# Self-attention row maxima: one matmul over a zero-padded tile and four row copies in place of four matmuls and one copy

## The chip, the cores and the metric

One NeuronCore of a Trainium2 chip runs the whole program. The metric is the device time of one execution in microseconds; the numbers given for the kernel before are from three runs. The profile and the trace are of one further execution of the same program, recorded by the hardware profiler.

## The reference

A decoder block with layer norms ahead of each part, on `x` of shape (4, 512, 128): self-attention, cross-attention over a short context, and a mixture of eight experts with two chosen per token. Only the self-attention is touched by the change:

```python
xq = jnp.einsum('bsh,oh->bso', x, wq)          # x is layer-normed, 4 x 512 x 128
xk = jnp.einsum('bsh,oh->bso', x, wk)
xv = jnp.einsum('bsh,oh->bso', x, wv)
xq = xq.reshape(bsz, N_HEADS, seqlen, HEAD_DIM)   # 16 heads of 64, a plain reshape
...
scores = jnp.einsum('bhid,bhjd->bhij', xq, xk) * SCALE
scores = jax.nn.softmax(scores, axis=-1)
out = jnp.einsum('bhij,bhjd->bhid', scores, xv)
```

Because the reshape does not transpose, one head holds 32 tokens with 16 positions each: 512 positions of 64 features. There are 4 x 16 = 64 such heads, and each has a softmax over 512 x 512 scores.

## The kernel before, in words

The three layers run one after the other; self-attention takes the first 575 us or so. It works on 8 parts of 256 tokens, each with 8 heads (HG = 8) of 512 positions (POS). A head is done in 4 blocks of 128 positions (KB = 4), so a part has 32 steps `k`. Parts 1 to 6 run in a hardware loop whose body holds two parts; part 0 and part 7 stand outside it. Each engine has its own instruction stream, written out by hand, and the streams meet at semaphores.

What is done for one head:

- TensorE computes the scores of each block of 128 queries against the 512 keys (`scores`, L537, fp32r), 11 steps ahead. VectorE reduces them to the negated maximum of each query (`maximum`, L402). The result is one column of 128 partitions for each block, four columns a head, in `neg_max` (four slots, used in turn).
- The maxima are needed as a row along the queries. `turn_maxima` (L540 to L547) does this on TensorE at the end of the step with k % 4 == 3: for each block it takes the column, broadcast to 64 columns, as the stationary operand and the identity as the moving one, so that 64 partitions of a PSUM tile `ov` each hold the row of 128 maxima. Four matmuls fill 512 columns. ScalarE then copies partition 0 of this tile, 512 columns, to partition 0 of `q_lo` (`max_row`, L351, at the start of the step with k % 4 == 0) and signals `max_rows_ready`.
- TensorE computes the transposed scores of each block of keys (`scores_t_of`, three steps ahead) in two matmuls: keys by queries (L578), and then a second one (L582) whose stationary operand `keys_ones` holds ones and the high part of the keys and whose moving operand `q_lo` holds the row of maxima in partition 0 and the low part of the queries. For the first block of a head this second matmul waits for `max_rows_ready`. The step is k % 4 == 1.
- ScalarE takes the exponential (L330), POOL adds up the four blocks (L286, L289), TensorE multiplies by the values (L558, fp32) and by ones for the totals (L565, fp32) into `ov`, and VectorE divides (L428 to L439). The two slots of `ov` are shared by the output of one head and the turned maxima of the next but one.

Beside this run the jobs of the next part, by the table `JOBS`: the sixteen query and key projections (`qk`, L511 to L513, evacuated by ScalarE in L319 and VectorE in L414 and L417) at steps 3 to 18, the values (`v`, L521, evacuated in L323) at steps 19, 22, 26 and 31, the token transpose at step 1 and the output projection of the part before at step 2. In ScalarE's stream, `max_row` of a step comes first, then the exponential, then the copy of the keys (L358, at k % 4 == 1), then the evacuation of the step's job. So the row copy of step 4 stands behind the evacuation of the job of step 3, and so on.

At the start POOL clears `q_lo`, sets `keys_ones` and `ones` (L269 to L271), and the engines wait for `ones_ready` to reach 4. After that POOL subtracts six pieces of the weights (L239).

Of the kernel before, what the change touches and what calls it, by code (L numbers as in the profile page):

```python
# [5 lines left out]
F32 = mybir.dt.float32  # L6
F32R = mybir.dt.float32r
U32 = mybir.dt.uint32
BF16 = mybir.dt.bfloat16
ALU = mybir.AluOpType  # L10
ACT = mybir.ActivationFunctionType
AX = mybir.AxisListType

P = 128
# [6 lines left out]
C, DH = 16, 64  # L21
GT = 32
# [4 lines left out]
KB = POS // P  # L27
# [130 lines left out]
def self_attention(nc, sb, psum, sem, t):  # L158
# [18 lines left out]
    ones = sb("ones", [P, DH], F32)  # L177
    ident_r = sb("ident_r", [P, P], F32R)
    attn = sb("attn", [P, C // 2, PT], F32)
    neg_max = sb("neg_max", [P, 4, KB], F32R)  # L180
    turned, inv_sum = sb("turned", [P, HALF], F32), sb("inv_sum", [P, HALF // 32], F32)
    moments, rstd = sb("moments", [P, NT, 2], F32), sb("rstd", [P, 2, NT], F32)

# [6 lines left out]
    sc = psum("scores", [P, 2, POS], F32)  # L190
    st = psum("scoresT", [P, 2, POS], F32)
    ov = psum("out_and_sum", [P, 2, POS], F32)
# [6 lines left out]
    w_hi_ready, w_ready, w_rest_ready, ones_ready = sem("w_hi_ready"), sem("w_ready"), sem("w_rest_ready"), sem("ones_ready")  # L199
# [5 lines left out]
    max_turned, max_rows_ready = sem("max_turned"), sem("max_rows_ready")  # L205
# [44 lines left out]
    with nc.Block() as block:  # L250
# [15 lines left out]
        @block.gpsimd  # L266
        def _(pool):
            for s in range(2):
                pool.memset(q_lo[s][:].bitcast(F32), 0.0).then_inc(ones_ready, 1)  # L269
            pool.memset(keys_ones[:].bitcast(F32), 1.0).then_inc(ones_ready, 1)  # L270
            pool.memset(ones[:], 1.0).then_inc(ones_ready, 1)  # L271

            def whole_tokens(target):
                pool.wait_ge(xT_ready, target + 1)
                pool.tensor_tensor(x_part[:], xT_hi[:].bitcast(F32), xT_lo[:].bitcast(F32), ALU.add)\
                    .then_inc(x_part_ready, 1)

            def sum_probs(m, g, ml):

                b, total = ml % KB, p_sum[:, ml // KB % 2, :]  # L280
                if b == 0:
                    return
                pool.wait_ge(p_ready, m + 1)
                if b == 1:
                    wait_for(pool, ov_full, g - 1)
                    pool.tensor_tensor(total, probs[:, (ml - 1) % PB, :], probs[:, ml % PB, :], ALU.add).then_inc(sum_step, 1)  # L286
                else:
                    pool.wait_ge(sum_step, g * (KB - 2) + b - 1)
                    pool.tensor_tensor(total, total, probs[:, ml % PB, :], ALU.add)\  # L289
                        .then_inc(p_sum_ready if b == KB - 1 else sum_step, 1)  # L290

            def steps(part, slot, has_before, has_next):
                for k in range(STEPS):
                    ahead = k + LAG_ST
                    if has_next or ahead < STEPS:
                        sum_probs(part * STEPS + ahead, part * HG + ahead // KB, ahead)
                    if k == 6 and has_next:
                        whole_tokens(part + 1)

            weights_low(pool, range(2, len(WEIGHT_PIECES)))  # L300
            whole_tokens(0)
            for m in range(LAG_ST):
                sum_probs(m, m // KB, m)
            for_parts(pool, steps)

        @block.scalar
        def _(act):
            root(act, work, root_wanted, root_ready)
            act.wait_ge(w_loaded, 48)
            for w, cs in WEIGHT_PIECES:  # L310
                act.activation(w_hi[:, w, cs], twice(w_raw[:, w, cs]), ACT.Copy).then_inc(w_hi_ready, 1)

            def evacuate(job, slot, part):
                (kind, i), bank = job, bank_of(job, part)
                if kind == "xt":
                    act.activation(xT_hi[:], bank[:, 0:PT], ACT.Copy).then_inc(xT_hi_ready, 1)
                elif kind == "qk":

                    act.activation(qk[slot][:, :, :, i, :], bank.rearrange("p (w g t) -> p w g t", w=2, g=HG),  # L319
                                   ACT.Copy).then_inc(hi_ready, 1)  # L320
                elif kind == "v":
                    wait_for(act, ov_full, part * HG + 2 * i + 2 if not isinstance(part, int) or part >= 0 else 0)
                    act.activation(vals[:, 2 * i:2 * i + 2, :, :], bank.rearrange("p (g b d) -> p g b d", g=2, b=KB),  # L323
                                   ACT.Copy).then_inc(v_ready, 1)

            def exponentials(m, ml, g):

                act.wait_ge(st_full, m + 1)
                wait_for(act, ov_full, g - 1)
                act.activation(probs[:, ml % PB, :], st[:, ml % 2, :], ACT.Exp, scale=DH ** -0.5).then_inc(p_ready, 1)  # L330

            def steps(part, slot, has_before, has_next):
                jobs = jobs_of(has_before, has_next)
                for k in range(STEPS):
                    if k % KB == 0 and (k > 0 or has_before) and (has_next or k // KB + 1 < HG):
                        max_row(part * HG + k // KB + 1, k // KB + 1, slot)
                    if has_next or k + LAG_ST < STEPS:
                        ahead = k + LAG_ST
                        exponentials(part * STEPS + ahead, ahead, part * HG + ahead // KB)
                    if k % KB == 1 and (has_next or k + 2 * KB < STEPS):  # L340
                        ahead = k // KB + 2
                        high_keys(part * HG + ahead, ahead, part + ahead // HG, slot)
                    if k in jobs and jobs[k][0] != "wo":
                        act.wait_ge(job_full, jobs_before(part) + FIRST_JOBS.index(jobs[k]) + 1)
                        evacuate(jobs[k], 1 - slot, part)

            def max_row(g, gl, slot):

                act.wait_ge(max_turned, g + 1)
                row = q_lo[slot if gl < HG else 1 - slot][0:1, gl % HG].rearrange("p c t -> p (c t)")  # L350
                act.activation(row, ov[0:1, (gl + 1) % 2, :], ACT.Copy).then_inc(max_rows_ready, 1)  # L351

            def high_keys(g, gl, own_part, slot):


                s = slot if gl < HG else 1 - slot
                act.wait_ge(hi_ready, (own_part + 1) * C)
                act.activation(keys_ones[DH:P, gl % 2, :], qk[s][0:DH, 1, gl % HG].rearrange("p c t -> p (c t)"),  # L358
                               ACT.Copy).then_inc(keys_ones_ready, 1)

            def first(job):
                act.wait_ge(job_full, FIRST_JOBS.index(job) + 1)
                evacuate(job, 0, -1)

            for job in FIRST_JOBS:
                if job[0] != "v":
                    first(job)
            act.activation(ident_r[:], ident[:], ACT.Copy).then_inc(ident_ready, 1)
            act.wait_ge(ones_ready, 4)
            for g in range(2):  # L370
                high_keys(g, g, 0, 0)
            for kind, i in START:
                if kind == "v":
                    first((kind, i))
                elif kind == "turn":
                    max_row(i, i, 0)
                elif kind == "st":
                    exponentials(i, i, i // KB)
            for_parts(act, steps)
            root(act, t["work2"], root_wanted, root_ready, EARLY_TILES, 2)  # L380

        @block.vector
        def _(dve):
# [15 lines left out]

            def maximum(m, ml):  # L400
                dve.wait_ge(sc_full, m + 1)
                dve.tensor_reduce(neg_max[:, ml // KB % 4, ml % KB:ml % KB + 1], sc[:, ml % 2, :], AX.X, ALU.max,  # L402
                                  negate=True).then_inc(max_ready, 1)

            def rest(job, slot, part):
# [61 lines left out]
                        if k < FIRST_MEANS + MEANS_EARLY:  # L467
                            chain.link(dve.bn_stats(t["stats2"][:, k - FIRST_MEANS, :], x[:, k - FIRST_MEANS, :]))

            dve.wait_ge(ones_ready, 4)  # L470
            for job in FIRST_JOBS:
                if job[0] != "v":
                    rest(job, 0, -1)
# [14 lines left out]
        def _(pe):  # L488
# [51 lines left out]
            def turn_maxima(g, gl):  # L540

                pe.wait_ge(max_ready, (g + 1) * KB)
                wait_for(pe, attn_ready, g - 2)
                for b in range(KB):
                    last = pe.matmul(ov[0:DH, (gl + 1) % 2, b * P:(b + 1) * P],
                                     neg_max[:, gl % 4, b:b + 1].broadcast_to([P, DH]), ident_r[:], start=True, stop=True)
                last.then_inc(max_turned, 1)  # L547

            def weighted(g, gl, half, has_next):

# [60 lines left out]

                    project(job, 0, (qk_ready, job[1] - 3) if job[0] == "qk" else None, -1)
            pe.wait_ge(qk_ready, C)
            pe.wait_ge(ones_ready, 4)
            pe.wait_ge(ident_ready, 1)
            pe.wait_ge(wv_loaded, 32)
            for kind, i in START:
# [843 lines left out]
```

## Time and profile before

| | |
|---|---|
| median of 3 runs | 919.63 us (917.85 to 922.47) |
| profiled execution | 925.08 us, its span 923.3 us |
| TensorE busy | 862.1 us, 93% |
| VectorE busy | 599.8 us, 65% |
| ScalarE busy | 447.0 us, 48% |
| POOL busy | 365.5 us, 40% |
| mean granted TensorE clock | 0.955 of full speed |

The engines are written PE (TensorE matmul), PEld (TensorE weight load, overlaps PE), DVE (VectorE), ACT (ScalarE) and POOL. Matmul records are pipelined: one that starts while another is under way overlaps it, and a record that starts together with its own weight load includes the time of that load. The profile is of one execution; its span runs from the first to the last instruction.

### The profile page before, as it was taken

How to read it: one execution, taken by the hardware profiler on the slowest of the kernel's cores; microseconds unless marked ns; L12 is line 12 of the kernel's file. 1: busy time of each engine (PE TensorE's matmuls, PEld its weight loads, DVE VectorE, ACT ScalarE, POOL GpSimd, SP SyncE). 2: the span in 40 equal slices, each digit the busy share in tenths (PEclk: the TensorE clock that was granted, in tenths of full speed). 3: DMA queues.
4: the chain of work that ended last, by engine and by line, in shares of the span. 5: the costliest groups of instructions: out<-in, count | busy, mean ns of one | idle time of the engine just before them, and what ended most of it. 6: DMA issues, size and time to landing. Idle time of an engine off the chain costs nothing. (4 is left out here: it accounts for less than half of the span.)

```text
span 923.3 us, 16502 instructions
## 1 busy us (share of the span) xinstructions
PE 862.1 (93%) x5460; PEld 620.1 (67%) x5460; DVE 599.8 (65%) x1388; ACT 447.0 (48%) x803; POOL 365.5 (40%) x303
## 2 busy tenths in 40 slices
PE   3999999999899999899999998699999479999998
PEld 3676676676576676576676665567666368888887
DVE  4777677587477677567677585745886575555554
ACT  3765565465355555456555564335455452323222
POOL 7154444444344444444444465527676240000000
PEclk9999999999899999899999999569999669999999
DMA  4000000000000000000000100900000000000000
GB/s 140 1 2 1 2 1 1 2 1 1 3 2 1 2 1 1 3 2 1 2 1 1 41 1 13 252 1 1 1 0 1 1 0 1 12 0 11 0 11 11
DMA packets 17719, 12.17 MB, mean 13 GB/s; under 512 B 9440, under 2 KB 16864, under 8 KB 17520
## 3 DMA queue, kind: packets, MB, share of 16 engines
q1 hardware_dynamic: 17648, 11.24, 4.3%
q8 instruction: 43, 0.70, 0.3%
q14 instruction: 28, 0.23, 0.1%
HBM read 10.19 MB, written 1.05 MB: 12 GB/s over the span
## 5 line engine op out<-in xcount | busy, mean ns | idle before, releaser
L289 POOL TENSOR_TENSOR p_sum<-p_sum,probs 128x512 f32<-128x512 f32 x128 | 163.4, 1276 | 167.1 <-ACT probs L330 164.7
L402 DVE TENSOR_REDUCE neg_max<-scores 128x1 fp32r<-128x512 f32 x256 | 175.2, 686 | 68.9 <-PE scores L537 65.8
L330 ACT ACTIVATE probs<-scoresT 128x512 f32<-128x512 f32 x256 | 150.5, 589 | 55.0 <-PE scoresT L582 49.5
L558 PE MATMUL out_and_sum<-probs,vals_self 128*64 128x256 f32 x1024 | 140.3, 396 | 0.0
L286 POOL TENSOR_TENSOR p_sum<-probs 128x512 f32<-128x512 f32 x64 | 81.9, 1280 | 128.8 <-ACT probs L330 128.8
L319 ACT ACTIVATE qk<-projected 128x512 fp32r<-128x512 f32 x120 | 71.0, 592 | 98.9 <-PE projected L513 98.1
L578 PE MATMUL scoresT<-qk 128*128 128x512 f32 x256 | 110.9, 433 | 6.1 <-issue 6.1
L558 PEld LDWEIGHTS out_and_sum<-probs,vals_self 128*64 128x64 f32 x1024 | 62.8, 137 | 65.2 <-issue 34.6
L582 PE MATMUL scoresT<-q_lo,keys_ones 128*128 128x512 f32 x256 | 103.8, 405 | 0.7
L537 PE MATMUL scores<-qk 128*128 128x512 f32 x256 | 102.1, 400 | 2.1 <-DVE qk L417 1.5
L1213 ACT ACTIVATE gate<-g 128x512 f32<-128x512 f32 x72 | 42.9, 597 | 118.1 <-PE u L1334 118.0
L1288 DVE TENSOR_TENSOR hidden<-gate,u 128x512 f32<-128x512 f32 x72 | 49.3, 687 | 76.9 <-ACT gate L1213 76.7
L414 DVE TENSOR_TENSOR q_lo<-projected,qk 64x256 fp32r<-64x256 f32 x120 | 51.3, 428 | 50.0 <-ACT qk L319 47.4
L1345 PEld LDWEIGHTS y<-down,hidden 128*128 128x128 f32 x576 | 74.5, 192 | 9.7 <-issue 4.4
L1345 PE MATMUL y<-down,hidden 128*128 128x128 f32 x576 | 75.1, 276 | 4.0 <-DVE hidden L1288 4.0
L511 PE MATMUL projected<-xT_hi,wqk_hi 128*128 128x256 f32 x240 | 72.6, 303 | 2.4 <-DVE xT_lo L411 2.4
L820 POOL TENSOR_TENSOR e_lo<-e,e_hi 128x512 fp32r<-128x512 f32 (+1 forms) x40 | 52.1, 1302 | 55.0 <-ACT e_hi L894 54.9
L578 PEld LDWEIGHTS scoresT<-qk 128*128 128x128 f32 x256 | 49.1, 192 | 31.6 <-issue 28.5
L513 PE MATMUL projected<-xT_hi,wqk_lo 128*128 128x256 f32 x240 | 68.2, 284 | 0.0
L512 PE MATMUL projected<-xT_lo,wqk_hi 128*128 128x256 f32 x240 | 68.1, 284 | 0.0
L511 PEld LDWEIGHTS projected<-xT_hi,wqk_hi 128*128 128x128 f32 x240 | 45.8, 191 | 18.1 <-issue 10.8
L537 PEld LDWEIGHTS scores<-qk 128*128 128x128 f32 x256 | 48.7, 191 | 13.7 <-DVE neg_max L402 2.0
(204 smaller groups left out, 1603.2 us busy)
## 6 DMA issues: line engine op xcount, KB each, us to landing
ctx_rep<-in_ctxT SPq DMA_DIRECT2D x4, 616.0 KB, 7.7
up<-in_up SPq DMA_DIRECT2D x2, 1024.0 KB, 6.8
x_res<-in_x SPq DMA_DIRECT2D x4, 256.0 KB, 3.5
down<-in_down SPq DMA_DIRECT2D x1, 1024.0 KB, 8.9
out<-x_res SPq DMA_DIRECT2D x4, 256.0 KB, 2.3
attn<-in_wqT SPq DMA_DIRECT2D x1, 512.0 KB, 4.9
attn<-in_wkT SPq DMA_DIRECT2D x1, 512.0 KB, 6.9
wvT<-in_wvT SPq DMA_DIRECT2D x1, 512.0 KB, 7.0
```

The source lines that it names most:

```text
L286: pool.tensor_tensor(total, probs[:, (ml - 1) % PB, :], probs[:, ml % PB, :], ALU.add).then_inc(sum_step, 1)
L289: pool.tensor_tensor(total, total, probs[:, ml % PB, :], ALU.add)\
L319: act.activation(qk[slot][:, :, :, i, :], bank.rearrange("p (w g t) -> p w g t", w=2, g=HG), ACT.Copy).then_inc(hi_ready, 1)
L330: act.activation(probs[:, ml % PB, :], st[:, ml % 2, :], ACT.Exp, scale=DH ** -0.5).then_inc(p_ready, 1)
L402: dve.tensor_reduce(neg_max[:, ml // KB % 4, ml % KB:ml % KB + 1], sc[:, ml % 2, :], AX.X, ALU.max, negate=True).then_inc(max_ready, 1)
L511: pe.matmul(out, hi, xT_hi[:], start=True, stop=False)
L513: last = pe.matmul(out, lo, xT_hi[:], start=False, stop=True)
L537: pe.matmul(sc[:, ml % 2, :], flat(0)[:, b * P:(b + 1) * P], flat(1), start=True, stop=True)\
L558: pe.matmul(ov[DH * odd:DH * odd + DH, gl % 2, 0:HALF], vals[:, gl, b, :], probs[:, (gl * KB + b) % PB, HALF * odd:HALF * odd + HALF], sta ...
L578: pe.matmul(out, keys, flat(0), start=True, stop=False)
L582: pe.matmul(out, keys_ones[:, k // KB % 2, b * P:(b + 1) * P], q_lo[s][:, g_of].rearrange("p c t -> p (c t)"), start=False, stop=True).the ...
L1345: last = pe.matmul(y[:, e % 2, i * D:(i + 1) * D], hidden[:, c % 3, i * P:(i + 1) * P], down[:, c, :], start=(c % 2 == 0 and i == 0), stop ...
```

## The change

`neg_max` gets 128 columns in each of its four slots instead of 4, and POOL clears the tile once at the start. The maxima of block b of a head go to column 32 b of the slot (GT = 32); the other columns stay zero. `turn_maxima` issues one matmul with the whole slot of 128 columns as the stationary operand and the identity as the moving one. Its output has the row of block b in partition 32 b, 128 columns wide. `max_row` collects the row with four copies of 1 x 128, from the partitions 0, 32, 64 and 96 to partition 0 of `q_lo`; the last one signals. The waits for `ones_ready` go from 4 to 5. One line is added ahead of `max_row`, so that L351 becomes the L353 of the kernel after.

```diff
-    neg_max = sb("neg_max", [P, 4, KB], F32R)
+    neg_max = sb("neg_max", [P, 4, P], F32R)
...
+            pool.memset(neg_max[:].bitcast(F32), 0.0).then_inc(ones_ready, 1)
...
-                act.activation(row, ov[0:1, (gl + 1) % 2, :], ACT.Copy).then_inc(max_rows_ready, 1)
+                for b in range(KB):
+                    last = act.activation(row[:, b * P:(b + 1) * P], ov[GT * b:GT * b + 1, (gl + 1) % 2, 0:P], ACT.Copy)
+                last.then_inc(max_rows_ready, 1)
...
-                dve.tensor_reduce(neg_max[:, ml // KB % 4, ml % KB:ml % KB + 1], sc[:, ml % 2, :], AX.X, ALU.max,
+                dve.tensor_reduce(neg_max[:, ml // KB % 4, ml % KB * GT:ml % KB * GT + 1], sc[:, ml % 2, :], AX.X, ALU.max,
                                   negate=True).then_inc(max_ready, 1)
...
-                for b in range(KB):
-                    last = pe.matmul(ov[0:DH, (gl + 1) % 2, b * P:(b + 1) * P],
-                                     neg_max[:, gl % 4, b:b + 1].broadcast_to([P, DH]), ident_r[:], start=True, stop=True)
-                last.then_inc(max_turned, 1)
+                pe.matmul(ov[:, (gl + 1) % 2, 0:P], neg_max[:, gl % 4, :], ident_r[:], start=True, stop=True).then_inc(max_turned, 1)
```

The waits `ones_ready, 4` of ScalarE, VectorE and TensorE become `ones_ready, 5`.

## Rows read from the trace of the kernel before

**Rows 1.** The page's totals of busy time, share of the span and instructions.

```profile
PE 862.1 (93%) x5460; PEld 620.1 (67%) x5460; DVE 599.8 (65%) x1388; ACT 447.0 (48%) x803; POOL 365.5 (40%) x303
```

**Rows 2.** Waits of PEld, 0 to 580: line, releaser, total us, times, longest.

```profile
PEld scoresT L582 <- ACT q_lo L351: 6.3, 13, 0.5
```

**Rows 3.** Instructions by source line: duration ns min/median/max, first and last start, forms.

```profile
L545 PEld LDWEIGHTS out_and_sum<-ident_r,neg_max x256: 131/135/138, 35.1 to 560.0; 128*64 128x64 f32 x128
L351 ACT ACTIVATE q_lo<-out_and_sum x64: 568/572/590, 35.7 to 560.3; 1x512 fp32r<-1x512 f32 x64
```

**Rows 4.** Timeline (start us, us, engine, line, tiles, idle before), back edge of the loop.

```profile
243.90 0.29 PEld L578 LDWEIGHTS scoresT<-qk 128*128 128x128 f32 x1 [3.46 <-issue]
```

**Rows 5.** Timeline, projection straight after a weighted-values group, PE and PEld.

```profile
204.80 0.19 PEld L511 LDWEIGHTS projected<-xT_hi,wqk_hi 128*128 128x128 f32 x1 [0.39 <-issue]
204.91 0.19 PEld L512 LDWEIGHTS projected<-xT_lo,wqk_hi 128*128 128x128 f32 x1
...
205.02 0.28 PE L512 MATMUL projected<-xT_lo,wqk_hi 128*128 128x256 f32 x1
```

**Rows 6.** Timeline, a head whose row copy stands behind a qk job.

```profile
200.55 0.31 PEld L545 LDWEIGHTS out_and_sum<-ident_r,neg_max 128*64 128x64 f32 x4 [0.38 <-issue]
...
201.01 0.28 PE L512 MATMUL projected<-xT_lo,wqk_hi 128*128 128x256 f32 x1
...
202.29 0.57 ACT L351 ACTIVATE q_lo<-out_and_sum 1x512 fp32r<-1x512 f32 x1
...
203.00 0.39 PE L578 MATMUL scoresT<-qk 128*128 128x512 f32 x1
203.00 0.19 PEld L582 LDWEIGHTS scoresT<-q_lo,keys_ones 128*128 128x128 f32 x1
...
203.23 0.39 PE L582 MATMUL scoresT<-q_lo,keys_ones 128*128 128x512 f32 x1
...
205.82 0.60 ACT L319 ACTIVATE qk<-projected 128x512 fp32r<-128x512 f32 x1 [0.88 <-PE projected L513]
```

**Rows 7.** ScalarE copies by form, then two neighbours in the timeline (cross-attention, expert weights).

```profile
L1186 ACT ACTIVATE up_hi<-up 128x512 fp32r<-128x512 f32 x9 | 5.0, 615 | 2.1 <-PEq L760 2.1
...
L841 ACT ACTIVATE xwq_hi<-early 128x128 fp32r<-128x128 f32 x1 | 0.3, 292 | 0.0
...
578.62 0.29 ACT L841 ACTIVATE xwq_hi<-early 128x128 fp32r<-128x128 f32 x1
578.83 1.21 ACT L842 ACTIVATE head_row_r<-early 16x1232 fp32r<-16x1232 f32 x1
```

**Rows 8.** Timeline, ScalarE, cross-attention: three neighbours without idle time.

```profile
695.84 0.59 ACT L874 ACTIVATE sums<-out_and_sum 64x512 f32<-64x512 f32 x1
696.45 0.59 ACT L875 ACTIVATE outs<-out_and_sum 64x512 f32<-64x512 f32 x1
696.94 0.58 ACT L893 ACTIVATE e<-scores 104x512 f32<-104x512 f32 x1
```

**Rows 9.** Timeline, a head whose row copy stands behind a v job.

```profile
219.99 0.57 ACT L351 ACTIVATE q_lo<-out_and_sum 1x512 fp32r<-1x512 f32 x1
220.17 0.40 PE L578 MATMUL scoresT<-qk 128*128 128x512 f32 x1
...
220.61 0.19 PEld L582 LDWEIGHTS scoresT<-q_lo,keys_ones 128*128 128x128 f32 x1 [0.49 <-ACT q_lo L351]
220.62 0.51 PE L582 MATMUL scoresT<-q_lo,keys_ones 128*128 128x512 f32 x1
```

**Rows 10.** Timeline, a head whose row copy stands behind no job.

```profile
227.01 0.59 ACT L351 ACTIVATE q_lo<-out_and_sum 1x512 fp32r<-1x512 f32 x1 [1.46 <-PE out_and_sum L545]
...
227.56 0.40 PE L578 MATMUL scoresT<-qk 128*128 128x512 f32 x1
227.65 0.19 PEld L582 LDWEIGHTS scoresT<-q_lo,keys_ones 128*128 128x128 f32 x1
...
227.79 0.39 PE L582 MATMUL scoresT<-q_lo,keys_ones 128*128 128x512 f32 x1
```

**Rows 11.** Timeline, POOL, the start: its first subtraction.

```profile
12.97 2.45 POOL L239 TENSOR_TENSOR wqk_lo<-attn,wqk_hi 128x512 fp32r<-128x512 f32 x1 [4.28 <-ACT wqk_hi L311]
```

More of the change, by code:

```diff
@@ L368, in _ @@
             act.activation(ident_r[:], ident[:], ACT.Copy).then_inc(ident_ready, 1)
-            act.wait_ge(ones_ready, 4)
+            act.wait_ge(ones_ready, 5)
             for g in range(2):
@@ L468, in steps @@
                             chain.link(dve.bn_stats(t["stats2"][:, k - FIRST_MEANS, :], x[:, k - FIRST_MEANS, :]))
-            dve.wait_ge(ones_ready, 4)
+            dve.wait_ge(ones_ready, 5)
             for job in FIRST_JOBS:
@@ L613, in _ @@
             pe.wait_ge(qk_ready, C)
-            pe.wait_ge(ones_ready, 4)
+            pe.wait_ge(ones_ready, 5)
             pe.wait_ge(ident_ready, 1)
```

## The prediction

> **What bounds the kernel now.** I read the totals of the page first: TensorE is busy for 93% of the span [rows 1], so in self-attention a microsecond taken from its queue is worth nearly a microsecond, and one added is lost. Then I asked who makes its weight loads wait, over the self-attention stage (0 to 580 us). Most entries there are the gap between fp32 and fp32r matmuls, which the change does not touch. The one entry that ends in a line of the change is the second transposed-score matmul (L582) waiting for the row copy (L351) [rows 2]: 13 times, 6.3 us. ScalarE is thus off the path in most heads, but not by much, and how much is what decides this case. So I took three heads from the timeline, one for each job that precedes the row copy, and read them backwards from the L582 whose step has b == 0, since it alone waits for `max_rows_ready`.
>
> The row copy and its turn matmul run 64 times [rows 3]. By the job table of the kernel they fall into these kinds. **J**, the copy stands behind a qk job (k = 4, 8, 12, 16 of parts 0 to 6): 28 heads. **V**, behind a v job (k = 20 of parts 0 to 6, k = 0 of parts 1, 2, 4, 6, 7): 7 + 5 = 12 heads, and 12 of the 13 waits of [rows 2] are these. **N**, behind no job (k = 24 and 28 of parts 0 to 6, k = 4 to 24 of part 7): 14 + 6 = 20. Four are left: the two of the start, and two at the back edge of the loop (k = 0 of parts 3 and 5), where all engines restart together after TensorE's loads stood still for 3.46 us [rows 4].
>
> **TensorE's part of the change.** Removed: four matmuls of 128 columns whose stationary operand is 64 columns wide. Added: one of 128 columns with 128 stationary ones. After a change of format the projection's first weight load L511 starts at 204.80, the next at 204.91, and the second matmul at 205.02, 0.22 behind the first load [rows 5]. In a J head the turn stands between: its first load at 200.55, the same second projection matmul at 201.01, 0.46 behind [rows 6]. The four turns therefore cost 0.24 us. One turn with a full 128-column load costs one spacing of such loads, 0.11 to 0.12 us [rows 5]. So TensorE gains s = 0.12 us for each head, not three quarters of 0.24 = 0.18. The load of 64 columns is the shorter one (135 ns by [rows 3], 0.19 us for the full one of L511 in [rows 5]), and the change trades four short loads for one long. Bounds: 0.18 if the long load hides entirely, 0.06 if it costs its difference to the short one on top; I take 0.12. If nothing followed, 64 x 0.12 = 7.7 us would be won. The result of the turn is also ready 0.12 us sooner, so copy and TensorE's queue move together and the slack between them stays as it is.
>
> The load rule can be set beside this. The Trainium skill (TensorE: Matmul & The Clock Gate, LDWEIGHTS) puts a weight load at its columns over 1.2 per ns whatever the rows, 107 ns for 128 and 53 for 64; it speaks against counting the removed matmuls as the whole gain. The Trainium skill (same page, Weight-path perf modes) also says that a full 128-column load of a type other than FP32 can go faster; by that the gain would be nearer to 0.18. The fp32r loads of [rows 5], 0.11 apart, show no such speed.
>
> **ScalarE's part.** Removed: one copy of 1 x 512, 0.57 us behind another instruction, 0.59 from rest [rows 3]. Added: four of 1 x 128. The length of one: 128 x 128 takes 292 ns where 128 x 512 takes 615, both from SBUF [rows 7], so 384 columns are worth 0.32 us, and a 128-column copy from PSUM takes 0.59 - 0.32 = 0.27 us. What is open is their spacing. Neighbours that start at the same partition overlap: L875 to L893 is 0.49 us for an L875 of 0.59 [rows 8]. But L874 and L875 read different halves of the same PSUM tile, and they start 0.61 us apart for 0.59 us of length: no overlap, and 0.02 on top (8 such pairs) [rows 8]. The four new copies start at partitions 0, 32, 64 and 96, each another one than its predecessor's. So I take no overlap: 4 x 0.27 + 3 x 0.01 = 1.11 us against 0.59. The row is ready D = 0.52 us later. Bounds: D = 0.19 if they overlap as L841 and L842 do (starts 0.21 apart for 0.29 of length [rows 7], so some 0.17 here; 3 x 0.17 + 0.27 = 0.78), and 0.60 with 0.03 more per copy.
>
> The Trainium skill states such a behaviour for VectorE (VectorE: DVE Perf Modes, Two Vector instructions with no wait between them): an instruction whose input starts in another quadrant of 32 partitions than the last one from that memory is held until all earlier ones have finished. The pair in [rows 8] is what that would look like on ScalarE.
>
> **What each kind pays.** A row copy's end reaches the load of L582 after 0.05 us (219.99 + 0.57 to 220.61) [rows 9], and load to matmul needs 0.11 [rows 5]. L582 goes 0.23 behind L578 if nothing holds it [rows 6].
>
> - J: the copy ends at 202.29 + 0.57 = 202.86, the load starts at 203.00 and the matmul at 203.23 [rows 6]. Spare: 0.14 - 0.05 = 0.09 before the load, 0.23 - 0.11 = 0.12 behind it, together 0.21. Late by 0.52 - 0.21 = 0.31, less s: **+0.19** x 28 = +5.3 us.
> - V: the load waits, and the matmul starts 0.45 behind L578 where 0.23 would do [rows 9]. No spare, as 0.11 behind the load the matmul is already bound by it: 0.52 - 0.12 = **+0.40** x 12 = +4.8 us.
> - N: the copy starts as soon as the turn is done (227.01) and ends at 227.60; load 227.65, matmul 227.79, on time [rows 10]. Spare 0.14 - 0.11 = 0.03: 0.52 - 0.03 - 0.12 = **+0.37** x 20 = +7.4 us.
> - The other four: +0.1 for one of the start, -0.12 each for the other three: -0.3 us.
>
> Sum: +17.2 us. In the timeline around the three heads TensorE has no other wait that could swallow this: what stands between is the format gap, which moves with it. The exponentials behind the copy start some 0.6 us later (the copy's length alone grows by 0.52, and the overlap of about 0.1 goes), since the first of them reads partition 0 again and so cannot overlap either. Behind them on ScalarE are queued a job's copy, another exponential and the copy of the keys. Who waits for them is TensorE (L578 two steps on, the projection into the same bank), VectorE and POOL's sums. The burst has room: the next job's copy at 205.82 still finds ScalarE idle for 0.88 us [rows 6]. So I cost this at nothing; without that cover a head would lose up to 0.6 more.
>
> **At no cost.** POOL's added memset of 512 columns: POOL stands idle for 4.28 us before its first subtraction waits for ScalarE [rows 11], and 0.5 us of that is taken. The waits for a fifth `ones_ready` are met long before their engines come to them. The maximum writes its column at another stride, one element a partition, same length. Without the cover of POOL's idle time the memset would cost those 0.5 us.
>
> **Against its own time.** The profiled execution took 925.1 us (span 923.3) and would take 942.3. The median of the runs is 919.6, 0.6% under it; the steps are counts of instructions, so the same sum applies: 919.6 + 17.2 = 936.8, said as **937**.
>
> **Rivals.**
>
> 1. *The copies overlap although their partitions differ* (D = 0.19). J pays nothing and gains 0.12 (-3.4), V +0.07 x 12 (+0.8), N +0.04 x 20 (+0.8), the rest -0.5: -2.3 us, 917.3. The point from which it decides is D = 0.23: J still gains 0.10 x 28 = 2.8 there, and V loses 0.11 x 12, N 0.08 x 20, together 2.9. For it: the pairs that start at one partition. Against: the pairs of [rows 8]. The Trainium skill (ScalarE: Activation LUTs, What ACT_TABLE_LOAD costs) has back-to-back ACTIVATEs overlap by about 93 ns, each of 186 ns and 0.833 ns a column, without a condition; four would then take 3 x 200 + 293 = 893 ns by its figures, and this rival is that rule.
> 2. *Overlap, and the long load hides too* (s = 0.18): -64 x 0.18 = -11.5, V +0.19 x 12 = +2.3, N +0.16 x 20 = +3.2: -6.0 us, 913.6. It needs both bounds at once.
> 3. *The spare in J is not there*: the burst of copies on ScalarE at the head's start (job, row, exponential, job, exponential, keys), now 0.6 us longer, holds back something else, and J pays as V does: 28 x 0.21 = +5.9 more, 943. Against it: the 0.88 us of idle time behind this burst [rows 6].
>
> **How the numbers follow.** Forecast 0.74, rival 1 0.14, rival 2 0.05, rival 3 0.07. The forecast's own bounds: s by 0.06 each way moves 3.8 us, D between 0.47 and 0.60 about -3 and +5 (60 heads): 930 to 945. If only two of the three changes of partition keep the copies apart, D is 0.41 and the sum +10.6, with s = 0.18 as well +6.8, which is 926. The range 926 to 945 takes this and rival 3 in and leaves rivals 1 and 2 out. About 0.5% (4.6 us) is what a measurement of this kernel can tell from no change: slower 0.81, same 0.14, faster 0.05.
>
> **What the profile after would show.** Copies of L353 some 0.27 us long and 0.28 apart; if they stand 0.17 apart, rival 1 holds. The first projection load 0.11 behind the turn's. The second transposed-score matmul of a J head some 0.54 us behind its first (now 0.23), of a V head 0.97 (now 0.45), of an N head 0.72; waits of its load for the row in 60 heads instead of 13. A J head 0.19 us longer from turn to turn, an N head 0.37. The prediction is wrong if rows arrive late and TensorE's queue absorbs it, or if they don't arrive late at all.

## The result and the profile after

| | before | after |
|---|---|---|
| first timing, median | 920.88 us (917.85 to 922.47, 4 runs) | 941.05 us (939.54 to 941.69, 4 runs) |
| second timing, median | 921.92 us (11 runs) | 940.15 us (6 runs) |
| span of the profiled execution | 923.3 us | 939.7 us |
| ScalarE busy | 447.0 us | 484.1 us |

The changed kernel is slower. The ratio is 1.0221 (95% interval 1.0188 to 1.0253) in the first timing and 1.0206 (1.0182 to 1.0229) in the second; against the same runs of before that is +20.2 and +18.2 us. The forecast was 937 us, +17.2.

The page's totals, the copies' row of its costliest groups, and TensorE's waits between 0 and 600 us for this line:

```profile
PE 866.8 (92%) x5268; PEld 610.3 (65%) x5268; DVE 601.5 (64%) x1388; ACT 484.1 (52%) x995; POOL 366.0 (39%) x304
...
L353 ACT ACTIVATE q_lo<-out_and_sum 1x128 fp32r<-1x128 f32 x256 | 68.3, 267 | 32.9 <-PE out_and_sum L547 26.4 <-issue 4.2
...
PEld scoresT L582 <- ACT q_lo L353: 37.4, 63, 1.0
```

TensorE has 192 instructions fewer and does the same work in more time. What answers to [rows 2] has gone from 13 waits and 6.3 us to 63 waits and 37.4 us: nearly every head now waits for its row. (These are waits of the weight load; the matmul behind it loses less, as the load had some time to spare.)

The head whose row copy stands behind a qk job, in the timeline (start us, us, engine, line), against [rows 6]:

```profile
198.11 0.19 PEld L547 LDWEIGHTS out_and_sum<-ident_r,neg_max 128*128 128x128 f32 x1 [0.38 <-issue]
...
198.22 0.19 PEld L514 LDWEIGHTS projected<-xT_hi,wqk_hi 128*128 128x128 f32 x1
...
198.44 0.28 PE L515 MATMUL projected<-xT_lo,wqk_hi 128*128 128x256 f32 x1
...
199.73 1.10 ACT L353 ACTIVATE q_lo<-out_and_sum 1x128 fp32r<-1x128 f32 x4
...
200.44 0.39 PE L578 MATMUL scoresT<-qk 128*128 128x512 f32 x1
200.85 0.60 ACT L331 ACTIVATE probs<-scoresT 128x512 f32<-128x512 f32 x1
200.88 0.19 PEld L582 LDWEIGHTS scoresT<-q_lo,keys_ones 128*128 128x128 f32 x1 [0.36 <-ACT q_lo L353]
200.88 0.50 PE L582 MATMUL scoresT<-q_lo,keys_ones 128*128 128x512 f32 x1
...
201.22 0.40 PE L540 MATMUL scores<-qk 128*128 128x512 f32 x1
...
203.58 0.60 ACT L320 ACTIVATE qk<-projected 128x512 fp32r<-128x512 f32 x1 [0.49 <-PE projected L516]
...
207.02 0.19 PEld L547 LDWEIGHTS out_and_sum<-ident_r,neg_max 128*128 128x128 f32 x1 [0.39 <-issue]
```

The second projection matmul comes 0.33 us behind the first load of the turn (198.11 to 198.44), 0.46 before: TensorE's gain is 0.13 us. The four copies take 1.10 us where one took 0.57. The load of L582 waits for them. The exponential starts when they are done, with no overlap; the next job's copy still finds ScalarE idle, for 0.49 us instead of 0.88. The head is 8.91 us long from turn to turn (198.11 to 207.02).

A note on reading: a matmul record that starts together with its own load contains it. When L582 really moved its data is seen from the next matmul, 0.23 us behind it: 201.22 - 0.23 = 200.99, which is 0.55 us behind L578. The heads behind a v job and behind no job, against [rows 9] and [rows 10]:

```profile
226.72 1.09 ACT L353 ACTIVATE q_lo<-out_and_sum 1x128 fp32r<-1x128 f32 x4
226.89 0.40 PE L578 MATMUL scoresT<-qk 128*128 128x512 f32 x1
...
227.87 0.50 PE L582 MATMUL scoresT<-q_lo,keys_ones 128*128 128x512 f32 x1 [0.58 <-ACT q_lo L353]
...
228.21 0.40 PE L540 MATMUL scores<-qk 128*128 128x512 f32 x1
...
234.14 1.11 ACT L353 ACTIVATE q_lo<-out_and_sum 1x128 fp32r<-1x128 f32 x4 [1.33 <-PE out_and_sum L547]
...
234.69 0.39 PE L578 MATMUL scoresT<-qk 128*128 128x512 f32 x1
...
235.31 0.50 PE L582 MATMUL scoresT<-q_lo,keys_ones 128*128 128x512 f32 x1 [0.23 <-ACT q_lo L353]
...
235.65 0.40 PE L540 MATMUL scores<-qk 128*128 128x512 f32 x1
```

By the next matmul, L582 is 1.09 us behind L578 in the first (228.21 - 0.23 - 226.89) and 0.73 in the second.

### The profile page after: what moved, and what is told of

Its sections match the earlier page's. It is cut to its first block and busy times, and to the rows that moved or that the text cites. A ratio compares the mean times of both kernels' runs of the same rounds, so it can differ in the third digit from the quotient of the medians.

```text
span 939.7 us, 16311 instructions
## 1 busy us (share of the span) xinstructions
PE 866.8 (92%) x5268; PEld 610.3 (65%) x5268; DVE 601.5 (64%) x1388; ACT 484.1 (52%) x995; POOL 366.0 (39%) x304
## 5 line engine op out<-in xcount | busy, mean ns | idle before, releaser
L558 PE MATMUL out_and_sum<-probs,vals_self 128*64 128x256 f32 x1024 | 140.3, 396 | 0.0
L582 PE MATMUL scoresT<-q_lo,keys_ones 128*128 128x512 f32 x256 | 108.1, 422 | 13.5 <-ACT q_lo L353 12.3
L578 PE MATMUL scoresT<-qk 128*128 128x512 f32 x256 | 109.5, 428 | 5.1 <-issue 5.1
L558 PEld LDWEIGHTS out_and_sum<-probs,vals_self 128*64 128x64 f32 x1024 | 62.7, 137 | 65.3 <-issue 25.5
L353 ACT ACTIVATE q_lo<-out_and_sum 1x128 fp32r<-1x128 f32 x256 | 68.3, 267 | 32.9 <-PE out_and_sum L547 26.4
L582 PEld LDWEIGHTS scoresT<-q_lo,keys_ones 128*128 128x128 f32 x256 | 48.7, 190 | 38.1 <-ACT q_lo L353 37.4
L578 PEld LDWEIGHTS scoresT<-qk 128*128 128x128 f32 x256 | 48.5, 189 | 30.5 <-issue 27.6
```

The costliest lines, as they stand in the source:

```text
L353: last = act.activation(row[:, b * P:(b + 1) * P], ov[GT * b:GT * b + 1, (gl + 1) % 2, 0:P], ACT.Copy)
L558: pe.matmul(ov[DH * odd:DH * odd + DH, gl % 2, 0:HALF], vals[:, gl, b, :], probs[:, (gl * KB + b) % PB, HALF * odd:HALF * odd + HALF], sta ...
L578: pe.matmul(out, keys, flat(0), start=True, stop=False)
L582: pe.matmul(out, keys_ones[:, k // KB % 2, b * P:(b + 1) * P], q_lo[s][:, g_of].rearrange("p c t -> p (c t)"), start=False, stop=True).the ...
```

## Experiments

Two theories stood against each other on ScalarE: copies overlap if they start at the same partition and do not if they change it, or a copy costs its length wherever it starts (or never does). On TensorE the price of a full weight load was open. And behind both was the claim that the copies cost time only because the row comes late.

### Four copies from one partition

The four turn matmuls of before write the same row to 64 partitions, so the row can be collected from any of them without another change.

```diff
-                act.activation(row, ov[0:1, (gl + 1) % 2, :], ACT.Copy).then_inc(max_rows_ready, 1)
+                for b in range(KB):
+                    at = 0
+                    last = act.activation(row[:, b * P:(b + 1) * P], ov[at:at + 1, (gl + 1) % 2, b * P:(b + 1) * P], ACT.Copy)
+                last.then_inc(max_rows_ready, 1)
```

> The kernel before with its four turn matmuls, and only the row copy changed: four copies of 1 x 128, all from partition 0 (the same data as one copy of 1 x 512). Theory (copies that start at one partition overlap, those that change it do not): the copies stand 0.16 to 0.17 us apart, the row takes 0.73 to 0.75 us against 0.57 to 0.59, so D = 0.17. J heads keep their time (spare 0.21), V heads lose 0.17, N heads 0.14: 12 x 0.17 + 20 x 0.14 = +4.8 us, ratio 1.005. Rival (any copy costs its whole length of 0.27 to 0.28 us, whatever its partition): D = 0.52, J +0.31, V +0.52, N +0.49, together +24.7 us, ratio 1.027.

Measured: ratio 1.0026 (1.0000 to 1.0052). The timeline shows the row in a head behind a qk job:

```profile
204.31 0.72 ACT L353 ACTIVATE q_lo<-out_and_sum 1x128 fp32r<-1x128 f32 x4
204.94 0.57 ACT L330 ACTIVATE probs<-scoresT 128x512 f32<-128x512 f32 x1
```

Each copy lasts 0.25 us, so four end to end would be 1.0; in 0.72 they stand 0.16 apart (0.72 - 0.25 over 3). The exponential overlaps the last one as well: it starts at 204.94, before the row's end at 205.03. Splitting the copy is nearly free here; the interval leaves out the rival's 1.027 and holds the theory's 1.005 at its edge.

### The same copies from partitions 0 and 32 in turn

Against the run before it:

```diff
-                    at = 0
+                    at = GT * (b % 2)
```

> As the run with four copies from partition 0, but the copies read partitions 0, 32, 0, 32 in turn; the four turn matmuls write the same row to 64 partitions, so the data, the lengths and the count are the same and only the start partition changes. Theory: each change of start partition keeps a copy from overlapping its predecessor: copies 0.28 us apart, row 1.10 us, J +0.31, V +0.52, N +0.49, together +24.7 us, ratio 1.027. Rival (the partition does not matter): the same time as the run from partition 0, +4.8 us if that one overlaps.

Measured: ratio 1.0266 (1.0211 to 1.0320). The timeline of such a head:

```profile
201.49 1.09 ACT L353 ACTIVATE q_lo<-out_and_sum 1x128 fp32r<-1x128 f32 x4
202.60 0.60 ACT L330 ACTIVATE probs<-scoresT 128x512 f32<-128x512 f32 x1
```

One number in the source differs from the run before it, and the row takes 1.09 us instead of 0.72. The exponential, which reads from partition 0 again, starts 0.02 us after the last copy's end (202.58). This separates the start partition from the number of copies, and from TensorE, which does here exactly what it did before.

### One change of partition

Against the run from one partition:

```diff
-                    at = 0
+                    at = GT * (b // 2)
```

> The kernel before with four copies from partitions 0, 0, 32, 32: one change of start partition inside the row where the alternating run has three. Theory (the price is 0.12 us for each change): row 0.84 us against 0.57, D = 0.28: J +0.07, V +0.28, N +0.25, together +10.3 us, ratio 1.011. Rival (the first change costs most of it, or the price goes by the distance): another spacing at the one change than 0.28 us.

Measured: ratio 1.0090 (1.0061 to 1.0118).

```profile
205.43 0.85 ACT L353 ACTIVATE q_lo<-out_and_sum 1x128 fp32r<-1x128 f32 x4
```

Rows of 0.72, 0.85 and 1.09 us for none, one and three changes: 0.12 to 0.13 us for each change. The price adds up change by change. Whether it depends on the distance is answered in part: inside the rows every change is one of 32 partitions, and the only longer one is the return of the exponential from partition 96 to 0 in the changed kernel, which starts 0.02 us after the last copy's end, as it does from 32. No run changes the start partition by less than 32.

### TensorE's part alone

```diff
-                for b in range(KB):
+                for b in range(1):
```

in the changed kernel's `max_row`.

> The changed kernel with only the first of the four row copies; the rows of blocks 1 to 3 are left out of the shift, so part of the softmax shift is missing. It gives TensorE's part alone. Theory: s = 0.12 us a head, and the row is ready 0.30 us sooner than before, which takes back what V heads already waited (0.33 by the next matmul): 64 x 0.12 + 12 x 0.30 = -11.3 us against before, ratio 0.988. Rival (the long weight load hides, s = 0.18): -15 us, 0.984. Rival (the long load costs more, s = 0.06): -7.4 us, 0.992. If late rows are not what the change lost its time to, it stays near the changed kernel, 1.02.

Measured: 910.09 us, ratio 0.9877 (0.9824 to 0.9929). The point lies on s = 0.12, but the interval holds all three prices. The trace is sharper: from turn to turn the J heads take 8.60 us against 8.72 in the kernel before, and the N heads 6.94 against 7.07, so s is 0.12 and neither 0.06 nor 0.18. The V heads take 8.11 against 8.54, as what they already waited goes too. The run also settles the sign: with three copies less the same TensorE stream is 31 us faster than the changed kernel (941.05 - 910.09), so the loss is on the ScalarE side.

### Full weight loads in the kernel before

```diff
-                                     neg_max[:, gl % 4, b:b + 1].broadcast_to([P, DH]), ident_r[:], start=True, stop=True)
+                                     neg_max[:, gl % 4, b:b + 1].broadcast_to([P, P]), ident_r[:], start=True, stop=True)
```

(and the output on all 128 partitions.)

> The kernel before, its four turn matmuls with a stationary operand broadcast to 128 columns instead of 64, everything else as before. It measures the disputed price of a full weight load. Theory (a matmul of 128 columns behind a load of 128 is set by the load, 0.11 to 0.12 us): four cost 0.45 instead of 0.24 us, +0.21 a head, 64 x 0.21 = +13.5 us, ratio 1.015. Rival (the load hides behind the matmul before it, so that the columns moved set the time): no difference, 1.000.

Measured: ratio 1.0135 (1.0080 to 1.0191), clear of the rival's 1.000. The timeline of the turn behind the change of format:

```profile
196.25 0.66 PE L545 MATMUL out_and_sum<-ident_r,neg_max 128*128 128x128 f32 x4
196.75 0.33 PE L511 MATMUL projected<-xT_hi,wqk_hi 128*128 128x256 f32 x1
196.91 0.28 PE L512 MATMUL projected<-xT_lo,wqk_hi 128*128 128x256 f32 x1
```

From the first of the turn to the second projection matmul it is 0.66 us, with loads of 64 columns 0.46 [rows 6] and without the turn 0.22 [rows 5]. Four full turns cost 0.44 us, 0.11 each; the same columns are moved in both, and only the load's width differs.

### The row made earlier

If late rows are the whole loss, then the changed kernel should win as soon as they aren't late. The turn moves to the step k % 4 == 2, the copies to the start of k % 4 == 3:

```diff
-                    if k % KB == 0 and (k > 0 or has_before) and (has_next or k // KB + 1 < HG):
-                        max_row(part * HG + k // KB + 1, k // KB + 1, slot)
+                    if k % KB == KB - 1 and (has_next or k // KB + 2 < HG):
+                        max_row(part * HG + k // KB + 2, k // KB + 2, slot)
...
                         totals(part * HG + gl, gl)
-                        if has_next or gl + 2 < HG:
-                            turn_maxima(part * HG + gl + 2, gl + 2)
+                    if k % KB == KB - 2 and (has_next or gl + 2 < HG):
+                        turn_maxima(part * HG + gl + 2, gl + 2)
```

> The changed kernel with the turn matmul one step earlier (k % 4 == 2, where the stream of TensorE is fp32r anyway) and the four copies at the start of step k % 4 == 3, so that the row is ready over a microsecond ahead of its reader. Theory (the copies cost only through the late row): no head waits for the row, TensorE keeps s = 0.12 us a head, and the 0.33 us that V heads waited already before goes too: 64 x 0.12 + 12 x 0.33 = -11.7 us against the kernel before, ratio 0.987. Rival (the 0.6 us more of ScalarE time in a head delays the exponentials, and with them TensorE): the time stays above 0.992, and waits of L578 or L558 for the exponential appear.

> The kernel before with the same move alone: four turn matmuls in step k % 4 == 2, the one copy of 1 x 512 at the start of step k % 4 == 3. Theory: only the waits of the V heads go, 12 x 0.33 = -4.0 us, ratio 0.996; the rest as before, so that the changed kernel moved likewise is 7.7 us faster than this one. Rival (the four turns cost less in the middle of the fp32r stream than behind a change of format): the two moved kernels differ by less than 4 us.

Measured: the changed kernel moved, 907.65 us, ratio 0.9839 (0.9810 to 0.9869); the kernel before moved, 917.33 us, ratio 0.9953 (0.9937 to 0.9969). In the first, one load of L582 still waits for a row (0.4 us, in the first 60 us), where 63 did. The copies take as long as ever:

```profile
204.94 1.09 ACT L353 ACTIVATE q_lo<-out_and_sum 1x128 fp32r<-1x128 f32 x4
```

The rival's sign is there in name only: 20 loads of L578 now have the exponential as what came last, 0.4 us each, against 2 in the moved kernel before. But the waits of L578 are 80 in both and 42.5 against 41.6 us in all, so the later exponentials add 0.9 us at most.

The move alone gives the 4 us expected of the v-job heads. The moved changed kernel is the fastest of all, and it beats its forecast of 0.987 by about 3 us, just outside the interval. What a turn costs in its new place is read from the timelines of TensorE, first of the moved changed kernel, then of the moved kernel before:

```profile
203.18 0.40 PE L540 MATMUL scores<-qk 128*128 128x512 f32 x1
203.42 0.22 PE L547 MATMUL out_and_sum<-ident_r,neg_max 128*128 128x128 f32 x1
203.48 0.33 PE L514 MATMUL projected<-xT_hi,wqk_hi 128*128 128x256 f32 x1
203.65 0.28 PE L515 MATMUL projected<-xT_lo,wqk_hi 128*128 128x256 f32 x1
```

```profile
206.36 0.40 PE L537 MATMUL scores<-qk 128*128 128x512 f32 x1
206.60 0.41 PE L545 MATMUL out_and_sum<-ident_r,neg_max 128*64 128x128 f32 x4
206.84 0.33 PE L511 MATMUL projected<-xT_hi,wqk_hi 128*128 128x256 f32 x1
207.01 0.28 PE L512 MATMUL projected<-xT_lo,wqk_hi 128*128 128x256 f32 x1
```

The first projection starts 0.06 us behind the turn, but its record holds part of its own load (0.33 us long instead of 0.28), so the second one is the measure again. It comes 0.23 us behind the turn (203.42 to 203.65) and 0.41 behind the first of four (206.60 to 207.01). Without a turn it would be one spacing of such matmuls, 0.12. So the one turn costs 0.11 us, as it does behind the change of format, and its full load does not hide behind the 512 columns of the scores matmul. The four cost 0.29 here, 0.05 more than there. That makes s = 0.18 between the two moved kernels, but it is the price of the four that moved. The rival of that run (four turns are cheaper in the stream) falls: the two moved kernels differ by 9.7 us (64 x 0.18 would be 11.5).

Against the kernel before, the 3 us beyond the forecast come from the 14 turns that stand ahead of a v job, whose matmuls are fp32. In the changed kernel the fp32r turn stands between the fp32 totals and the fp32 values:

```profile
246.92 0.60 PE L565 MATMUL out_and_sum<-p_sum,ones 128*64 128x256 f32 x4
247.46 0.33 PE L547 MATMUL out_and_sum<-ident_r,neg_max 128*128 128x128 f32 x1
247.71 1.07 PE L524 MATMUL projected<-wvT,x_part 128*32 128x256 f32 x16
```

Moved, it stands behind the scores, which are fp32r as well, and the values follow the totals at once:

```profile
226.14 0.40 PE L540 MATMUL scores<-qk 128*128 128x512 f32 x1
226.37 0.22 PE L547 MATMUL out_and_sum<-ident_r,neg_max 128*128 128x128 f32 x1
226.52 1.07 PE L524 MATMUL projected<-wvT,x_part 128*32 128x256 f32 x16
...
235.08 0.60 PE L565 MATMUL out_and_sum<-p_sum,ones 128*64 128x256 f32 x4
235.61 1.07 PE L524 MATMUL projected<-wvT,x_part 128*32 128x256 f32 x16
```

And in the kernel before, values behind scores without a turn between:

```profile
222.86 0.39 PE L537 MATMUL scores<-qk 128*128 128x512 f32 x1
223.18 0.64 PE L521 MATMUL projected<-wvT,x_part 128*32 128x256 f32 x8
```

From totals to values it is 0.79 us with the turn and 0.53 without, from scores to values 0.38 with it and 0.32 without. The turn costs 0.26 us in the first place and 0.06 in the second: 14 x 0.20 = 2.8 us, which the forecast of that run had left out.

### The changed kernel again

> The changed kernel itself, unchanged, timed in more rounds against the kernel before. The steps of the prediction give +17.2 us, ratio 1.0187. If the first result's 1.0221 was the scatter of single executions, the ratio comes nearer to 1.019; if the sum left out a cost of some 3 us that the profiled execution does not show, it stays at 1.022.

Measured: ratio 1.0206 (1.0182 to 1.0229), +18.2 us. The forecast's 1.0187 lies inside, but so does 1.022, so this ratio alone does not decide. Two other numbers do. From turn to turn this second profile has the same excess over the kernel before as the first, +16.9 us over 59 heads in both. And the executions differ in the granted clock: of the kernel before, over all timings, three runs at 0.955 take 925.0 us in the mean and nine at 0.963 take 919.1. At the same mean clock of 0.959 the kernel before takes 922.6 us (mean of 17 runs) and the changed kernel 940.2 (mean of 5): +17.6 us. So beyond what goes with the clock, no missing cost of 3 us is left.

## Why the prediction was right

Point by point, by the steps of the prediction:

- **The gain on TensorE, s = 0.12.** 0.13 in the rows of the head, 0.12 from turn to turn with one copy only, 0.11 for a full turn in the run with wide loads. The price of the load came from one spacing of [rows 5], and it held in both places of the turn ahead of a projection. The Trainium skill (TensorE: Matmul & The Clock Gate, LDWEIGHTS) lets a load's time go by its columns; the wide loads agree, at 0.11 us for 128 columns and 0.06 for 64.
- **The copy's length, 0.27, and the row, 1.11.** Measured 267 ns in the mean and 1.09 to 1.12 us.
- **No overlap across start partitions.** This carried the sign, from one kind of pair [rows 8] whose instructions (0.59 us) are twice as long as the new copies; the prediction could not know that it would hold for those. The runs with copies from one partition, from two in turn, and with a single change show it: 0.72, 1.09, 0.85 us. Rival 1 (overlap) fell, and with it rival 2.
- **What each kind pays.** Forecast J +0.19, V +0.40, N +0.37. From turn to turn J went from 8.72 to 8.91, V from 8.54 to 8.95 (+0.41), N from 7.07 to 7.44 (+0.37). Rival 3, that J pays as V, fell too. The forecast's three kinds add up to +17.5 us for 60 heads; measured are +16.9 for the 59 of them that have a next turn, as some pay 0.01 to 0.03 less than their kind.
- **A size that missed: the two back edges and the start.** Forecast -0.3 us together. The two heads at the back edge became 1.3 and 1.2 us shorter, and the first two 0.7 and 0.4 longer, together -1.4. The granted clock does that, as the view by stretches shows, of before, of after, of the second profile of after, and of the run with four copies from one partition (columns: stretch, its length, busy time and count of PE, PEld, DVE, ACT, POOL, then the clock, DMA share and GB/s):

```profile
243.00:257.00 14.00, 13.10 (x75) 9.63 (x76) 4.29 (x8) 3.98 (x7) 3.81 (x3) 0.76 0.01 2
```

```profile
30.00:40.00 10.00, 7.86 (x52) 3.53 (x54) 6.25 (x12) 5.33 (x12) 0.00 (x0) 0.83 0.00 0
250.00:264.00 14.00, 12.46 (x75) 8.92 (x76) 4.29 (x8) 4.64 (x11) 3.80 (x3) 0.88 0.01 2
```

```profile
30.00:40.00 10.00, 7.87 (x68) 4.05 (x67) 6.77 (x13) 6.83 (x14) 0.00 (x0) 1.00 0.00 0
```

```profile
241.00:255.00 14.00, 11.16 (x92) 8.02 (x90) 6.66 (x13) 4.74 (x11) 4.63 (x5) 1.00 0.02 4
```

  Behind the pause at the back edge the clock stood at 1.2 GHz for a shorter time in this execution (mean 0.88 against 0.76), and it dropped once at the start, where before it did not. The second profile of the changed kernel has no drop at the start. The run with four copies from one partition, which keeps the turns of before, has none at the first back edge, and that head takes 13.7 us instead of 16.6. So the drops come and go between executions; no run was made to show whether the change has a part in them. With these heads the profiled spans differ by 16.4 us: +16.9, -1.4, and about 0.9 for the last head and a start that came 0.5 us later.
- **A signature that missed in form.** The prediction said 0.54, 0.97 and 0.72 us from L578 to L582. The records show 0.44, 0.98 and 0.62, since each L582 now starts with its load; read by the next matmul they are 0.55, 1.09 and 0.73. It also named 60 waiting loads where 63 waited. For J and N the prediction gave the real start, for V it added D to a record that already held the load. The price D - s was not touched by that.
- **Hidden parts.** The memset takes 0.53 us, and POOL still waits for ScalarE behind it. The delay of the exponentials cost nothing visible: ScalarE kept 0.49 us of its 0.88 in J. The loads of L558 that wait last for the exponential went from 35 to 60, but all waits of L558 together stayed at 131, and at 47 us.

The median moved by 20.2 and 18.2 us in the two timings where the sum says 17.2. The second interval holds the sum, the first just misses it. In the executions of equal granted clock the difference is 17.6 us, so what the medians show beyond the sum goes for the most part with the clock of the single executions.

## What to carry to other kernels

An instruction count is no price: 192 matmuls fewer on an engine busy for 93% lost 2%, because the result went through four copies of which each started at another partition, on a chain with 0 to 0.21 us to spare. Before a change moves work to an idle engine, measure the slack of the one wait that leads back, for each kind of place in which it occurs; where it is short, make the intermediate result a step earlier, which here turned +2.1% into -1.6%. And look at the formats on both sides of a small matmul: the same fp32r turn costs 0.11 us ahead of an fp32r projection, 0.26 between two groups of fp32 matmuls, and 0.06 between an fp32r and an fp32 one. Price it by the second matmul behind it, as the record of the first may hold its own load.

## What the runs showed of the hardware that was not expected

- The held start is additive, and it comes in both directions between partitions 0 and 32: 0.12 to 0.13 us for each change of start partition on ScalarE, for 1 x 128 copies of 0.25 to 0.27 us, and the next instruction pays once more when it goes back to partition 0. The Trainium skill (VectorE: DVE Perf Modes, Two Vector instructions with no wait between them) states for VectorE that an instruction whose input starts in another quadrant of 32 partitions than the last one read from that memory starts only when all earlier ones have finished. The trace agrees with that for ScalarE, on reads of PSUM from partitions 0, 32, 64 and 96: the next starts 0.01 to 0.02 us after the end.
- A single turn of 128 columns with a full load costs 0.11 us ahead of a projection, behind a format change and behind a 512-column matmul alike. Four with loads of 64 columns cost 0.24 us in the first place and 0.29 in the second.
